# Four row buffers in layer 1's routing, and a SyncE that asks for stores without waiting for them

### What does this kernel compute?

```python
x = x + _L1_ffn_ref(_layernorm(x, axis=-1)[None], L1_ffn_gate_w, ...)[0]

def _L1_ffn_ref(x, gate_w, gate_b, w1, w2, w3):
    logits = jnp.einsum('bsd,de->bse', x, gate_w) + gate_b
    probs = jax.nn.softmax(logits, axis=-1)
    top_probs, top_idx = jax.lax.top_k(probs, 2)
    top_probs = top_probs / jnp.sum(top_probs, axis=-1, keepdims=True)
    dispatch = jnp.sum(jax.nn.one_hot(top_idx, 16) * top_probs[..., None], axis=-2)
    h1 = jnp.einsum('bsd,edh->bseh', x, w1)
    h2 = jnp.einsum('bsd,edh->bseh', x, w2)
    hidden = jax.nn.silu(h1) * h2
    expert_out = jnp.einsum('bseh,eho->bseo', hidden, w3)
    return jnp.einsum('bseo,bse->bso', expert_out, dispatch)
```

### What was edited?

`route` has four row buffers instead of two. SyncE asks, group by group, for the row store, then the result rows, then the group's share of weights, and waits for no landing until all five groups have been asked for. The first group's store has a semaphore of its own, `first_saved`. VectorE waits only at group 4, for the first group's transposes and its store.

```diff
-        row = [m.sb(f"row{i}", (ROWS, GROUP, C)) for i in range(2)]
+        row = [m.sb(f"row{i}", (ROWS, GROUP, C)) for i in range(4)]
...
-        weights_in, kept = m.sem("weights_in"), m.sem("kept")
-        tick = m.sem("tick")
+        weights_in, kept, first_saved = m.sem("weights_in"), m.sem("kept"), m.sem("first_saved")
...
             for g in range(GROUPS):
                 tiles = slice(g * GROUP, (g + 1) * GROUP)
+                sp.wait_ge(row_ready, g + 1 + START)
+                rows_dma(sp, K.rows_dram[g * GROUP:(g + 1) * GROUP].rearrange("t p c -> p t c"), row[g % 4],
+                         saved if g else first_saved)
                 rows_dma(sp, sums[0:NODES].rearrange("(t p) c -> p t c", p=ROWS)[:, tiles, :], K.X[:, tiles, :], kept)
-                sp.wait_ge(row_ready, g + 1 + START)
-                rows_dma(sp, K.rows_dram[g * GROUP:(g + 1) * GROUP].rearrange("t p c -> p t c"), row[g % 2], saved)
                 for e in range(shares[g + 1], shares[g + 2]):
                     weights(e)
-                sp.wait_ge(saved, g * 32 + 32 + START)
-                carry(sp, tick)
+            sp.wait_ge(first_saved, 32 + START)
+            sp.wait_ge(saved, (GROUPS - 1) * 32 + START)
...
-                if g >= 2:
-                    dve.wait_ge(t_done, g - 1 + START)
-                    dve.wait_ge(saved, (g - 1) * 32 + START)
+                if g >= 4:
+                    dve.wait_ge(t_done, g - 3 + START)
+                    dve.wait_ge(first_saved, 32 + START)
                 for u in range(GROUP):
-                    last = v.tensor_scalar(row[g % 2][:, u, :], K.X[:, g * GROUP + u, :], mv[:, u, 0:1],
+                    last = v.tensor_scalar(row[g % 4][:, u, :], K.X[:, g * GROUP + u, :], mv[:, u, 0:1],
                                            rstd[:, u:u + 1], ALU.subtract, ALU.mult)
...
-                transpose_group(nc, K, row[g % 2], ps_t).then_inc(t_done, 1)
+                transpose_group(nc, K, row[g % 4], ps_t).then_inc(t_done, 1)
```

### Where does the old version spend its time?

How to read it: one execution, slowest core, us unless ns; L and a number is a source line. 1 busy time by engine, 2 the same in 40 slices (tenths; PEclk the granted TensorE clock), 3 DMA queues, 4 the chain that set the end, 5 groups by cost and what they waited for, 6 DMA issues and landing times. The chain is left out here.

```text
span 2200.0 us, 41293 instructions
## 1 busy us (share of the span) xinstructions
PE 1942.4 (88%) x11982; PEld 1629.6 (74%) x11982; DVE 1449.7 (66%) x3643; ACT 1109.7 (50%) x2190; POOL 496.7 (23%) x554
## 2 busy tenths in 40 slices
PE   5978989889877689994999999699999858999998
PEld 3556767667644579993558888588888747999997
DVE  3779999878767655553655334899999564444443
ACT  3546666656747436662544443566666212333332
POOL 1101111158504235544100000000000003544443
PEclk9999999989975589997999999899999859999999
DMA  3024343410575112227104333122210363533232
GB/s 87 0 63 128 128 141 121 139 41 1 148 193 197 36 49 70 71 65 165 29 11 123 86 87 79 52 57 57 57 57 28 111 238 108 147 76 76 48 48 34
DMA packets 90536, 189.74 MB, mean 86 GB/s; under 512 B 14117, under 2 KB 58304, under 8 KB 90442
## 3 DMA queue, kind: packets, MB, share of 16 engines
q1 hardware_dynamic: 72778, 157.19, 24.5%
q0 software_dynamic: 17664, 31.47, 6.8%
HBM read 124.10 MB, written 64.52 MB: 86 GB/s over the span
## 5 line engine op out<-in xcount | busy, mean ns | idle before, releaser
L2341 PEld LDWEIGHTS experts_ps_h<-experts_xt,experts_up 128*128 128x128 f32 x2944 | 352.9, 194 | 10.3 <-issue 3.3
L2341 PE MATMUL experts_ps_h<-experts_xt,experts_up 128*128 128x128 f32 x2944 | 354.2, 278 | 3.0 <-DVE experts_xt L2463 1.8
L2943 PE MATMUL gat_ps_o<-Y,QT 125*125 125x256 f32 x1250 | 273.9, 379 | 0.0
L2943 PEld LDWEIGHTS gat_ps_o<-Y,QT 125*125 125x125 f32 x1250 | 232.7, 188 | 33.8
L2401 ACT ACTIVATE experts_down<-down 128x1024 f32 (+1 forms) x120 | 138.8, 1157 | 176.0 <-DVE experts_out L2451 77.6
L2353 PE MATMUL experts_ps_o<-experts_down,experts_hid 128*128 128x256 f32 x960 | 227.0, 380 | 0.0
L1294 PE MATMUL adj_ps_w<-adj_one_k,adj_one_s 128*125 128x500 bf16 x1000 | 173.6, 302 | 37.6 <-DVE adj_one_k L1214 29.3
L2433 DVE COPY experts_up<-up 128x1024 f32 (+1 forms) x184 | 122.5, 695 | 107.9 <-issue 71.0
L2353 PEld LDWEIGHTS experts_ps_o<-experts_down,experts_hid 128*128 128x128 f32 x960 | 173.4, 191 | 18.8
L2300 POOL DMA_INDIRECT experts_rows<-expert_rows,slot_src x120 | 120.2, 1002 | 175.9 <-POOLq L2068 89.3
L2605 PE MATMUL mid_ps_g<-Yp,mid_wide 125*125 125x512 f32 x625 | 159.6, 405 | 0.0
(11 more groups left out here) (432 smaller groups left out, 3858.9 us busy)
## 6 DMA issues: line engine op xcount, KB each, us to landing
adjacency<-adj_tile SPq DMA_DIRECT2D x25, 683.6 KB
adjacency_t<-adj_tile_t SPq DMA_DIRECT2D x25, 683.6 KB
XN<-adjacency SPq DMA_DIRECT2D x25, 683.6 KB
XN<-adjacency_t SPq DMA_DIRECT2D x25, 683.6 KB
up<-in_L_ffn_w SPq DMA_DIRECT2D x32, 512.0 KB
QT<-adjacency_t SPq DMA_DIRECT2D x12, 683.6 KB
down<-in_L_ffn_w SPq DMA_DIRECT2D x16, 512.0 KB
adj_in<-adjacency_t SPq DMA_DIRECT2D x7, 683.6 KB
```

Of the source, the lines that this page charges most:

```text
L2341: last = nc.tensor.matmul(ps[:, h * 128:(h + 1) * 128], w[:, k * H + h * 128:k * H + (h + 1) * 128], xt[b][:, k, :], start=(k == 0), stop= ...
L2943: last = nc.tensor.matmul(ps_o[b][0:ROWS, 0:C], prob_t[:, s * ROWS:(s + 1) * ROWS], K.Y[:, s, :], start=(s == 0), stop=(s == TILES - 1))
```

### What were the times without the change?

| | |
|---|---|
| time, median of 3 (lowest, highest) | 2201.57 us (2199.96, 2204.52) |
| profiled execution, its own time | 2201.73 us |
| its span in the profile | 2200.0 us |
| TensorE busy | 1942.4 us (88%) |
| VectorE busy | 1449.7 us (66%) |
| ScalarE busy | 1109.7 us (50%) |
| GpSimd busy | 496.7 us (23%) |
| hardware DMA queue | 157.19 MB, 24.5% of 16 engines' span |

### Faster or slower?

New time over old: 0.9975, so close to no change.

| | before | changed |
|---|---|---|
| time, median of 11 each (lowest, highest) | 2202.87 us (2199.9, 2204.52) | 2196.04 us (2193.8, 2199.4) |
| ratio to before, 95% interval | 1 | 0.9975 (0.9967 to 0.9983) |
| span of the profiled execution | 2200.0 us | 2192.8 us |
| final add of layer 1's attention (start of the last L2840) | 1739.37 | 1738.57 |
| the routing's last transposes, start | 1774.70 | 1768.15 |

The ratio is worth 5.5 us (3.7 to 7.3). The last two lines are differences of starts in one execution, so whatever differs earlier drops out: of the 7.2 us between the two spans, 0.80 us lie ahead of the stage and 5.71 us inside it. From the experts' first transposes to the end it is 366.68 us before and 365.99 us after.

What follows compares the result with a forecast made beforehand. The prediction took a chain hopping between VectorE and TensorE, held up by row-store landings, as the bound. Removing waits of 0.24 + 5.63 = 5.87 us was to give 2195.7 us, between 2193.2 and 2198.6.

Steps and rivals of the forecast that it cites:

- a chain through VectorE and TensorE: Routing: normalise a group, transpose it, form its logits, choose; two row buffers put store landings into this chain.
- The first of the three waits: VectorE before group 2's rows: 0.64 us, swallowed by the 1.25 us wait for the first logits.
- The sum of the other two: VectorE before the rows of groups 3 and 4: 0.24 + 5.63 = 5.87 us gained on the path.
- the forecast of 2195.7 us: Whole kernel: predicted time after the change, between 2193.2 and 2198.6 us.
- a chance of 0.68: Whole kernel: faster by over 0.2%; 0.29 was given for within 0.2%, 0.03 for slower.
- the gain would reach the end of the kernel: Last choice to experts: VectorE busy 34.52 of 45 us, DMA at 0.21, so experts just start earlier.
- The way to a slower end: Full queues: last row store or early experts' weights land after slots are found; experts some 10 us later, about 2211 us.

Runs made afterwards that it cites:

- the trimmed number: Changed kernel plus added constant matmuls on TensorE: 20 before the first transposes, 9 in the gaps, 11 after the last logits; 0.9946 of the kernel before, stage 81.19 us.

### Why was the prediction right?

The prediction said that a chain through VectorE and TensorE sets the end of the routing, and that two row buffers put landings of row stores into this chain: right. With two row buffers VectorE waited 0.64, 0.24 and 5.63 us for row stores to land; in the changed kernel it waits for none, TensorE's idle time before the last transposes falls from 5.79 to 0.23 us, and the stage, counted from the final add of layer 1's attention to the experts' first transposes, shrinks from 93.95 to 88.24 us. That is the main cause of the outcome: one wait of 5.63 us, before the last group's rows, for the store of the group two before it. The whole kernel took 0.9975 (0.9967 to 0.9983) of its time before, 5.5 us less of 2202.87.

The first of the three waits, 0.64 us, would count for nothing, because VectorE waits for TensorE's first logits right after it: right. The logits came out when they did, and VectorE's wait for them grew from 1.25 to 1.80 us.

The sum of the other two, 0.24 + 5.63 = 5.87 us: right within 0.2 us. The last transposes came 5.75 us earlier in the stage (29.58 us after the add instead of 35.33) and the experts 5.71 us. What is missing is mainly the 0.15 us that VectorE still stands ahead of the last group's rows, where it waits for nothing that the profile shows. The medians differ by 6.83 us; the profiles place 5.71 us in this stage, and the rest lies within the scatter of single runs (2193.8 to 2199.4 us after).

That the forecast of 2195.7 us met the measured 2196.04 us within 0.4 us is partly luck: it started from 2201.57 us, the median of three runs, and the median of eleven is 2202.87. It also put a chance of 0.68 on a gain of over 0.2%; 0.25% was measured, with an interval that begins at 0.17%.

That the gain would reach the end of the kernel: right. From the experts' first transposes on, the kernel takes 366.68 us before and 365.99 us after.

The way to a slower end, late stores or weights that hold up the gathers: it didn't arise. With the weights of eight experts ahead of four of the five stores, so that the last store was asked for 58 us after the add, the experts started 88.32 us after the add, as in the changed kernel. With all weights behind the stores it was 88.36 us.

What the prediction left open is which half of the edit does the work, and the runs answer it. Four buffers with SyncE as before took 0.9975 of the time before and 88.20 us in the stage: all of the gain. The new SyncE (store first, no wait for landings) with two buffers took 0.9997 (0.9988 to 1.0006) and 93.04 us, with a wait of 4.89 us back in its place. Three buffers with the new SyncE gave 88.34 us. The store was slow because it shared the queues with result rows and weights: asked for ahead of them all, it was done in about 3.9 us, VectorE waited for none even with two buffers, and the stage took 88.36 us. Not waiting brought SyncE little, because its asks took longer while the DMA engines were busy throughout, and so did the landing: from the rows of the third group to the landing of their store it took 18.2 us in the kernel before and 17.9 us with the new SyncE and two buffers. A SyncE that keeps the new order but waits as before wasn't tried.

After the change the routing hangs on TensorE at a granted clock of 0.50 to 0.53. Matmuls of constants in its gaps held the clock at 1.00 until the last group, cut the stage from 88.24 to 81.75 us, and the kernel took 0.9929 (0.9915 to 0.9944) of the time before: faster than both kernels. With too many of them (36 before the first transposes, 18 in each gap) the stage took 90.86 us.

### What carries over to other kernels?

A wait for a store counts where the buffer's next rows are due before the store has landed; take the due time and the landing time from the rows, and add just the buffers that put the landing ahead, here one and not two (three buffers were run with the new SyncE alone). If SBUF has no room, the same is had by asking for the stores first and for bulk loads behind them, as long as the loads have slack later on. Once a DMA wait is out of a chain of small steps, look at TensorE's granted clock in that stretch: it may be the next limit, and filling its gaps pays only up to their length.

### What did the runs show of the hardware?

- While the DMA engines were busy throughout (DMA share 1.02 from 1758.25 to 1766.05, with two buffers and the new SyncE) SyncE's asks themselves were slow: a pair of weight loads took it 0.90 us at the start of the stage and 3.04 us in the middle of it, so a later store was asked for 7.7 us after its rows were ready, with no semaphore in the way.
- A row store of 625 KB was done in about 3.9 us with the queues otherwise empty (about 270 GB/s while it moved), and 8.6 us after its first ask in queues that moved 374 GB/s in all meanwhile, the store included.
- TensorE's granted clock was 0.50 in the changed kernel's routing from the first transposes on, behind 6.64 us in which TensorE idled. With added matmuls from 1.8 us after the attention's last one on, and no later gap over 0.83 us up to the last group, it stayed at 1.00, and fell within the last group's logits. With 30 of them in front alone, matmuls were still at the upper rate behind a gap of 1.58 us and went to the lower one behind the next, of 1.18 us; with the trimmed number they stayed at the upper rate behind gaps of 1.34 and 1.11 us.
